# Who issues the softmax-sum transfers: ScalarE for 24 of 32 passes, with late loads spread and the orders laid out anew

## What was changed

- In passes 0 to 23 zrow, zout and zback are issued by ScalarE, in its own instruction order. Passes 24 to 30 stay with SyncE; pass 31 was with ScalarE before.
- zout's semaphore is split in two by parity of the pass.
- The broadcast load of the value bias in the lead-in is issued ahead of the seventh token load, once the second quarter of the K weights has landed; before, it came after the tenth token load.
- At the start of tile 3 the load of bp comes first; the residual rows 0 to 3 wait for exponentials 5, 11, 17 and 23 of the tile, the row bf for the 31st, and the loads of the feed-forward weights start eight exponentials earlier.
- The model that lays out the orders gets new landing times, one shared stream that transfers pass through one after another, and new weights of urgency and pace; so the order of every engine differs.

```diff
-LANDS = {"token": 10.6, "feature": 3.0, "zrow": 3.6, "zout": 1.5, "zback": 6.1, "turn": 4.0, "store": 2.1,
-         "resid": 5.9, "bcol": 3.6}
+LANDS = {"token": 2.2, "feature": 0.8, "zrow": 1.7, "zout": 1.7, "zback": 2.5, "turn": 0.4, "store": 0.4,
+         "resid": 0.5, "bcol": 3.1, "biases": 0.5, "wp": 0.4, "wf": 0.4, "bf": 1.2}
+MOVES = {"token": 2.4, "feature": 1.4, "zrow": 0.15, "zout": 0.15, "zback": 1.4, "turn": 1.4, "store": 1.7,
+         "resid": 2.4, "biases": 2.4, "wp": 2.4, "wf": 2.5, "bf": 2.5}
...
-        job("pool", "wf", c, ("made", ("K", 7, 7)), ("exp", first - 24 + 5 * c))
-    job("sp", "bcol", 0, ("made", ("O", 3, 1)))
+        job("pool", "wf", c, ("made", ("K", 7, 7)), ("exp", first - 32 + 5 * c))
+    job("sp", "bcol", 0, ("made", ("O", 3, 1)), ("bf", 0))
...
+    job("sp", "biases", 0, ("made", ("V", 7, 2, 1)))
     for s in range(4):
-        job("sp", "resid", s, ("made", ("V", 7, 2, 1)))
+        job("sp", "resid", s, ("biases", 0), ("exp", first + 4 + 6 * s))
+    job("pool", "bf", 0, ("made", ("V", 7, 2, 1)), ("exp", first + 30))
...
-        by = "sp" if k < 31 else "act"
+        by = "sp" if 23 < k < 31 else "act"
         job(by, "zrow", k, ("ycopy", k), ("ycopyb", k))
...
-PACE = [0.713, 1.104, 0.774, 1.003]
-IDLE = [-0.01, 0.05, 0.01, 0.03]
+PACE = [0.84, 0.927, 0.704, 1.02]
+IDLE = [-0.02, 0.1, 0.06, 0.04]
...
-        land(k, x + us + lag)
+        ended[k] = x + us
+        if k[0] in MOVES and e != "act":
+            pipe = max(pipe, x + us) + MOVES[k[0]]
+            land(k, pipe + lag)
+        else:
+            land(k, x + us + lag)
...
-    sp.append((-389.5, "consts", 2))
+    sp.append((-393.2, "consts", 2))
...
             elif kind == "zback":
-                A.wait_ge(s_zout, 16 * (key + 1))
-                A.wait_ge(s_ynorm, 2 * key)
+                A.wait_ge(s_zout[key % 2], 16 * (key // 2 + 1))
+                if key > 0:
+                    A.wait_ge(s_ynorm, 2 * key)
                 A.dma_start(out=zb[:], in_=zscr_d[key].partition_broadcast(64)).then_inc(s_zback, 16)
...
             elif kind == "consts" and key == 2:
+                S.wait_ge(s_w["wk", 0, 1], 16)
                 S.dma_start(out=bvb[:], in_=bv_d[0].partition_broadcast(128)).then_inc(s_bv, 16)
...
             elif kind == "resid":
-                if key == 0:
+                if key < 4:
                     S.wait_ge(s_unit, UNIT_N["V", 7, 2, 1])
+                    S.wait_ge(s_exp, 2 * BASE[3] + 5 + 6 * key)
```

More of the change, by code:

```diff
@@ L219, in job_us @@
             "x1root": 0.9, "ln3": 0.74, "turn": 1.25, "fadd": 0.6, "fstat": 1.51, "froot": 0.9, "final": 1.34,
-            "finish": 0.68, "store": 0.4, "resid": 0.4, "ones": 0.2, "load": 0.6, "wp": 1.0, "wf": 1.0, "bcol": 0.9,
+            "finish": 0.68, "store": 0.4, "resid": 0.4, "ones": 0.2, "load": 0.6, "wp": 1.0, "wf": 1.0, "bf": 1.0, "biases": 0.5, "bcol": 0.9,
             "biasrow": 2.0, "brow": 3.0}[kind]
-LANDS = {"token": 10.6, "feature": 3.0, "zrow": 3.6, "zout": 1.5, "zback": 6.1, "turn": 4.0, "store": 2.1,
-         "resid": 5.9, "bcol": 3.6}
+LANDS = {"token": 2.2, "feature": 0.8, "zrow": 1.7, "zout": 1.7, "zback": 2.5, "turn": 0.4, "store": 0.4,
+         "resid": 0.5, "bcol": 3.1, "biases": 0.5, "wp": 0.4, "wf": 0.4, "bf": 1.2}
+MOVES = {"token": 2.4, "feature": 1.4, "zrow": 0.15, "zout": 0.15, "zback": 1.4, "turn": 1.4, "store": 1.7,
+         "resid": 2.4, "biases": 2.4, "wp": 2.4, "wf": 2.5, "bf": 2.5}
 LAG = {"pe": 0.37, "dve": 0.3, "act": 0.26, "pool": 0.17, "sp": 0.2}
@@ L245, in job @@
     def job(engine, kind, key, *after):
-        jobs[kind, key] = (engine, job_us(kind, key), LANDS.get(kind, LAG.get(engine, 0.0)) if engine == "sp" else LAG.get(engine, 0.0),
+        jobs[kind, key] = (engine, job_us(kind, key), LANDS.get(kind, LAG.get(engine, 0.0)) if engine != "pe" else LAG["pe"],
                            [a for a in after if a is not None])
@@ L333, in jobs_of @@
                 s = v[1]
-                job("dve", "zadd", v[1:], ("made", v), ("x1", s - 1) if s else None)
+                job("dve", "zadd", v[1:], ("made", v), ("x1", s - 1) if s else None, None if s else ("biases", 0))
                 if v[2]:
@@ L344, in jobs_of @@
                 s = v[1]
-                job("dve", "fadd", v[1:], ("made", v), ("final", s - 1) if s else None)
+                job("dve", "fadd", v[1:], ("made", v), ("final", s - 1) if s else None, None if s else ("bf", 0))
                 if v[2]:
@@ L414, in jobs_of @@
     return jobs, lead, fills, attention
[L417 to L423, removed]
-PACE = [0.713, 1.104, 0.774, 1.003]
-IDLE = [-0.01, 0.05, 0.01, 0.03]
+URGENT = {"ycopy": 3.6, "evict": 2.8, "exp": 0.2, "mask": 12.6, "bound": 5.9, "cmax": 3.0, "croot": 3.5,
+          "negc": -9.1, "zrow": -5.4, "zinv": -0.4, "zout": 17.9, "zback": 13.9, "rstd": 0.5, "final": 2.6,
+          "fadd": -6.2, "store": 3.5, "zstat": -4.1, "x1": -4.8, "resid": 10.4, "stats": -0.7, "weights": 9.5,
+          "turn": 8.1, "x1root": -9.1, "ln3": -8.0, "finish": -8.7, "zroot": -7.6, "zadd": 7.2, "xstat": 5.3,
+          "ones": -13.0, "square": 2.2, "feature": 4.4, "fstat": -0.7, "apply": 3.3, "ynorm": 0.6, "froot": -0.8,
+          "norm": 2.5, "token": 1.8, "load": -0.7, "brow": -2.8, "wf": 0.3, "bcol": -3.3, "biasrow": 5.8,
+          "ycopyb": 0.5, "wp": -8.8, "bf": -6.0, "biases": -4.0}
+PACE = [0.84, 0.927, 0.704, 1.02]
+IDLE = [-0.02, 0.1, 0.06, 0.04]
 SWITCH = 0.1
@@ L436, in lay_out @@
     open_ = {e: {} for e in free}
-    left, follow = {}, {}
+    left, follow, ended, pipe = {}, {}, {}, 0.0
     streams = [list(attention), lead + [x for f in fills for x in f]]
@@ L450, in settle @@
         engine, _, _, after = jobs[k]
-        x = max([landed[a] - (jobs[a][2] if a[0] == k[0] and a[0] not in ("unit", "pv") and a in jobs else 0.2 if
-                              a in jobs and jobs[a][0] == engine == "dve" else 0.0) for a in after], default=0.0)
+        x = max([ended[a] if a[0] == k[0] and a[0] not in ("unit", "pv") and a in ended else landed[a] - (
+            0.2 if a in jobs and jobs[a][0] == engine == "dve" else 0.0) for a in after], default=0.0)
         if engine is None:
@@ L552, in make_order @@
     pool.append((-399.0, "load", 1))
-    pool.append((landed["made", ("V", 7, 2, 1)] + 0.5, "bf", 0))
-    sp.append((landed["made", ("V", 7, 2, 1)] + 0.5, "biases", 0))
     return [sorted(q, key=lambda item: item[0]) for q in (pe, dve, act, pool, sp)]
@@ L766, in build_nc @@
     s_zinv = sem("s_zinv")
-    s_zout = sem("s_zout")
+    s_zout = [sem(f"s_zout{i}") for i in range(2)]
     s_zback = sem("s_zback")
@@ L1536, in scalar_engine @@
                 A.dma_start(out=zscr_d[key].rearrange("(p f) -> p f", p=128),
-                            in_=zi[:, key % 2, :]).then_inc(s_zout, 16)
+                            in_=zi[:, key % 2, :]).then_inc(s_zout[key % 2], 16)
             elif kind == "zback":
-                A.wait_ge(s_zout, 16 * (key + 1))
-                A.wait_ge(s_ynorm, 2 * key)
+                A.wait_ge(s_zout[key % 2], 16 * (key // 2 + 1))
+                if key > 0:
+                    A.wait_ge(s_ynorm, 2 * key)
                 A.dma_start(out=zb[:], in_=zscr_d[key].partition_broadcast(64)).then_inc(s_zback, 16)
@@ L1647, in pool_engine @@
                 G.wait_ge(s_unit, UNIT_N["K", 7, 7])
-                G.wait_ge(s_exp, 2 * BASE[3] - 23 + 5 * key)
+                G.wait_ge(s_exp, 2 * BASE[3] - 31 + 5 * key)
                 G.indirect_dma_start(out=wfb[:, key, :], out_offset=None, in_=wf_d,
@@ L1653, in pool_engine @@
                 G.wait_ge(s_unit, UNIT_N["V", 7, 2, 1])
+                G.wait_ge(s_exp, 2 * BASE[3] + 31)
                 G.indirect_dma_start(out=bfb[:], out_offset=None, in_=bf_d,
@@ L1705, in sync_engine @@
                 S.dma_start(out=zscr_d[key].rearrange("(p f) -> p f", p=128),
-                            in_=zi[:, key % 2, :]).then_inc(s_zout, 16)
+                            in_=zi[:, key % 2, :]).then_inc(s_zout[key % 2], 16)
             elif kind == "zback":
-                S.wait_ge(s_zout, 16 * (key + 1))
+                S.wait_ge(s_zout[key % 2], 16 * (key // 2 + 1))
                 if key > 0:
```

## What the kernel has to compute

```python
def attn(x):                       # x: (4, 4096, 1024), 16 heads of 64
    q, k, v = heads(x @ Wq + bq), heads(x @ Wk + bk), heads(x @ Wv + bv)
    att = einsum('bhtd,bhsd->bhts', q, k) / 8
    att = where(causal and column % 4 != 3, att, -inf)
    return merge(softmax(att) @ v) @ Wp + bp

def ffn(x):                        # one of 8 matrices, picked by argmax(log_softmax(logits) + gumbel(u))
    return x @ W[idx] + b[idx]

x = x + layernorm(attn(layernorm(x)))
x = x + layernorm(ffn(layernorm(x)))
```

## The kernel as it stood

| | us |
|---|---|
| median of 3 runs | 739.63 (737.73 to 740.94) |
| the profiled execution | 736.16 |
| its span, slowest core (core 6) | 735.0 |
| spans of the eight cores | 725.6 to 735.0 |
| TensorE busy | 653.9 (89%) |
| ScalarE busy | 517.3 (70%) |
| DVE busy | 416.8 (57%) |
| GpSimd busy | 194.2 (26%) |
| share of the last-ending chain: TensorE, ScalarE, DVE, DMA | 61%, 13%, 7%, 7% |

### Profiler output for the unedited kernel

One profiled execution on the slowest core, in us unless ns is written; L12 is line 12 of the kernel. 1 busy time (PEld: TensorE's weight loads), 2 busy tenths in 40 slices (PEclk: granted clock), 3 DMA queues, 4 the chain that ended last, 5 costly groups with the idle time before them and its releaser, 6 DMA issues.

```text
span 735.0 us, 17657 instructions; the slowest of 8 cores (725.6 to 735.0 us)
## 1 busy us (share of the span) xinstructions
PE 653.9 (89%) x5678; PEld 356.2 (48%) x5691; DVE 416.8 (57%) x744; ACT 517.3 (70%) x600; POOL 194.2 (26%) x367
## 2 busy tenths in 40 slices
PE   1697889999879989999999999799999999999955
PEld 1353334454445555555655655355555555555422
DVE  4353655758757544533333333375766867677496
ACT  3333255334569888779998998698899898899246
POOL 1101232324524331111222213433531331331200
PEclk9998999999999999999999999999999999999978
DMA  8999265775657240220212213832233232222314
GB/s 201 140 217 186 71 131 145 173 144 130 109 139 150 75 97 16 46 44 7 55 31 44 45 31 55 219 63 71 62 99 90 72 101 87 88 88 88 130 30 143
DMA packets 82470, 71.91 MB, mean 98 GB/s; under 512 B 61776, under 2 KB 68176, under 8 KB 82384
## 3 DMA queue, kind: packets, MB, share of 16 engines
q1 hardware_dynamic: 73088, 59.38, 31.7%
q0 software_dynamic: 8928, 11.14, 10.3%
q10 hardware_dynamic: 368, 0.27, 0.1%
HBM read 60.66 MB, written 8.52 MB: 94 GB/s over the span
## 4 chain that ended last, share of the span: by engine, by line
PE 61%; ACT 13%; DVE 7%; issue 7%; DMA 7%; POOL 4%; ACTq 0%; DVEq 0%; SPq 0%; POOLq 0%
PE pj L893 19%; PE yab L1019 16%; ACT Pr L1451 11%; PE pj L938 11%; PE sps L961 6%; DMA wkb<-wk 3%; PE yab L938 3%; POOL Pr L1598 2%; DMA bpb<-bp 2%; PE sps L963 2%; DMA zr<-yev 1%; PE sps L1070 1%; DVE lnst L1099 1%; PE sps L1031 1%; DVE lnst L1100 1%
## 5 line engine op out<-in xcount | busy, mean ns | idle before, releaser
L1451 ACT ACTIVATE Pr<-sps,negc 128x1024 bf16<-128x1024 f32 (+1 forms) x416 | 428.9, 1081 | 90.3 <-PE sps L963 86.5
L1019 PE MATMUL yab<-Pr,Vsb 64*65 64x512 bf16 (+3 forms) x1900 | 266.4, 344 | 14.3 <-POOL Pr L1598 7.3
L1019 PEld LDWEIGHTS yab<-Pr,Vsb 64*65 64x65 bf16 x1900 | 117.3, 107 | 105.3 <-issue 56.9
L961 PE MATMUL sps<-QY,Ksb 64*128 64x512 bf16 (+2 forms) x480 | 153.3, 341 | 2.8 <-ACT Pr L1451 1.6
L963 PE MATMUL sps<-QY,Ksb 64*128 64x512 bf16 (+2 forms) x480 | 153.8, 342 | 0.0
L1598 POOL TENSOR_TENSOR Pr<-Pr,mk_sb 128x172 bf16<-128x172 bf16 x192 | 102.3, 551 | 146.1 <-ACT Pr L1451 144.6
L961 PEld LDWEIGHTS sps<-QY,Ksb 64*128 64x128 bf16 x480 | 44.4, 94 | 43.3 <-issue 17.4
L893 PE MATMUL pj<-wpb,QY 64*128 64x512 bf16 x384 | 58.5, 382 | 4.4 <-DVE zf L1235 3.5
L1125 DVE TENSOR_TENSOR Vsb<-pj,bvb 128x512 bf16<-128x512 f32 x44 | 29.1, 685 | 44.1 <-PE pj L893 36.4
L1223 DVE TENSOR_TENSOR QY<-yev,zb 64x512 bf16<-64x512 f32 x64 | 44.8, 700 | 14.5 <-DMA zb<-zscr 13.4
L963 PEld LDWEIGHTS sps<-QY,Ksb 64*128 64x128 bf16 x480 | 44.4, 94 | 1.7
(11 more groups left out here) (190 smaller groups left out, 885.4 us busy)
## 6 DMA issues: line engine op xcount, KB each, us to landing
xin<-xkv SPq DMA_DIRECT2D x21, 512.0 KB, 4.5
xr<-xq SPq DMA_DIRECT2D x16, 512.0 KB, 3.3
zb<-zscr SPq DMA_DIRECT2D x31, 256.0 KB
xin<-xq SPq DMA_DIRECT2D x12, 512.0 KB, 5.7
out<-xr SPq DMA_DIRECT2D x12, 512.0 KB, 2.7
wkb<-wk POOLq DMA_DIRECT2D x4, 512.0 KB, 11.9
wvb<-wv POOLq DMA_DIRECT2D x4, 512.0 KB, 7.8
wqb<-wq POOLq DMA_DIRECT2D x4, 512.0 KB, 14.9
```

The lines of the kernel that those rows point to most:

```text
L961: PE.matmul(sps[s % 2][:, 0, off:off + w], Ksb[0:64, g, hp, kc:kc + 128], QY[0:64, t, hp, n0:n0 + w], start=True, stop=True, tile_position ...
L1019: mm = PE.matmul(yab[0:65, 512 * hd + n0:512 * hd + n0 + w], Vsb[64 * row:64 * row + 64, c, 65 * h:65 * h + 65], Pr[64 * row:64 * row + 64 ...
L1451: A.activation(out=Pr[:, s % 4, :, 0:wide], in_=sps[s % 2][:, :, 0:wide], func=AF.Exp, bias=negc[:, k:k + 1], scale=0.125).then_inc(s_exp, 1)
```

## A guess before measuring

TensorE was taken to bound the kernel wherever nothing starves it, with ScalarE close behind. Two healed stalls gain 9 us, ScalarE costs 4, so minus 5 us gives 734.5 us, range 725 to 745.

## Timing with the edit

The edit cost 1.9% of the run time.

The changed kernel takes 752.4 us (751.3 to 754.3) where the kernel before, run again beside it, takes 738.7: 1.9% slower, ratio 1.0189 with a 95% interval of 1.0147 to 1.0230. The profiled execution took 753.0 us; its slowest core is core 0 with a span of 751.5 us.

The account below looks back on a forecast made before the run.

Parts of the forecast that it names:

- two stalls healed: Near 201 us and at the start of tile 3, small transfers starve TensorE; healing both was to gain 9 us.
- cost of 4 for ScalarE: Tile 2: ScalarE issues three transfers a pass, up to 12 us against 11 free, and its exponentials may wait; 4 us charged.
- first stall: Near 201 us DVE idles 6.79 us before a reciprocal needing zrow; ScalarE's queue was to give 4 us plus 1 of clock.
- second stall: Start of tile 3: bp's load holds DVE 7.85 us; loading bp first was to give some 3 us plus 1 of clock.
- strongest way to a slower kernel: Tiles 1 and 2: ScalarE limits, 16 passes lose 1 us each against 9 gained, about 747 us; chance of slower 0.24.

## Review

### Why the prediction was wrong

**The sign and the size.** Forecast were 734.5 us, 5 us faster; measured were 752.4 against 738.7, 13.7 us slower, outside the range of 725 to 745. The forecast was a sum of two stalls healed (minus 9) and a cost of 4 for ScalarE, which issues the transfers and waits whenever the chain is later than its order supposes. The step that failed is this cost: it was charged for ScalarE in tile 2 alone and had no term for the new order of every other engine, which the diff announces. The runs showed about 11 us for chain links that stand too early in the new orders, on DVE as well as on ScalarE. On the other side, the 5 of the 9 us that were to come from the first stall did not come when only the issuer was moved.

**The main cause.** The new orders place the links of the softmax-sum chain too early. With reciprocal, zout, zback and normalization of passes 0 to 23 put 2 to 5 us later in the orders, and nothing else altered, the changed kernel took 741.1 us instead of 752.4: 0.4% (0.1 to 0.8%) slower than the kernel before, instead of 1.9%. That shows early placement as the cause of about 11 of the 13.7 us. In the median of the cores TensorE is idle for 74.8 us in the kernel before, 86.7 in the changed one and 78.5 with the chain later.

The links are early measured against the landings. The change's model lets zrow land 1.7 us and zback 2.5 us after their issue has ended (before: 3.6 and 6.1); with the half microsecond of issue that is 2.2 and 3.0. In tile 0 of the changed kernel the profile says, from issue to landing (minimum, median, maximum), first zrow, then zback:

```profile
L1540 ACTq DMA_DIRECT2D zr<-yev x8: 497/500/569, 101.9 to 223.3; - x8
...
DMA to landing us min/median/max: 2.0/3.0/5.5
```

```profile
L1549 ACTq DMA_DIRECT2D zb<-zscr x7: 462/462/476, 109.7 to 219.8; - x7
...
DMA to landing us min/median/max: 3.3/4.3/7.5
```

Each engine runs its list in order, so an engine that reaches a link too early stands there with exponentials, evictions and token work behind it: DVE in front of zback (72.7 us in all on the slowest core, before 13.4; with the chain later 35.0), ScalarE in front of links that need a reciprocal or a zout (13.8 us in all in the median of the cores, before none). Tile 0 is 16 us longer than before on the median core and tile 1 is 5 shorter. Most of that is work moved from one to the other and stays with the chain later (tile 0 116.8 us instead of 121.9, before 106.0); of the time that came back, 7 us lie in tiles 0 and 1 and 4 in tiles 2 and 3. The clock had a part: the granted TensorE clock was 1.2 instead of 2.4 GHz for 13.7 us of tile 0 on the median core of the changed kernel, for 6.0 before and for 6.4 with the chain later; on the slowest core of the changed kernel it was only 6.8, so there the time went into waiting and moved work.

Three things stay open. The first is which link costs most. With the normalizations alone moved, DVE's wait for zback fell to 17.4 us and the kernel was still 2.0% (1.2 to 2.8%) slower than before. With SyncE as issuer ScalarE did not stand for the chain at all, and the kernel took 755.6 us. So neither of these two waits sets the time alone. The one that follows the time best is DVE's wait for zrow, in front of the reciprocal: in the median of the cores 17.6 us before, 27.7 in the changed kernel, 25.4 and 28.4 in the two variants just named, and 12.7 with the whole chain later. Moving the reciprocal alone was not tried. The second is why the links stand early. That the short landing times placed them so is read from the diff, which alters urgencies and pace as well; giving two of the times back to the model and laying out anew gave only 746.8 us, with another interleaving of TensorE's work, so that part is argued and not shown. The third is whether the kernel before would gain from the same shift; it was not tried there, where ScalarE does not stand for the chain and DVE stands 13.4 us for zback.

**The first stall.** The prediction said that zrow on ScalarE's own queue would shrink to the latency of a small transfer and give 5 us back. In the kernel before with only these three transfers moved to ScalarE, tile 0 took 106.4 us against 106.0, and the zrow near 201 us still took 4.7 us to its reciprocal (it had taken 8.1). That stall was also the worst of eight: in the same pass the way from issue to reciprocal took 4.5 to 8.1 us on the cores of the kernel before, 5.5 in the median, and 4.7 to 7.9 us, 6.2 in the median, with the issuer moved. The landings of zrow in passes 0 to 7, over all cores, went from 3.3 us in the median and 8.0 at most to 2.7 and 7.8. The queue of SyncE was only a small part of the delay; the DMA engines were busy 0.64 of that tile with tokens and transposes. The Trainium skill, page "DMA: Bandwidth & Descriptors", section "Issuing engines are not separate DMA queues", says that transfers issued from the scalar, sync or gpsimd engine run on the same 16 DMA engines and interleave there. The trace agrees in so far as the longest landing stayed and the median moved by 0.6 us.

**The second stall.** The prediction gave 4 us for a load of bp that comes first, ahead of the residual rows. The mechanism was right: the first add of tile 3 waited for no transfer, and TensorE worked 24.40 of 25 us there at full clock (before 20.41 at 0.93). Passes 22 to 24 together took 67.4 us instead of 70.1 on the median core, so 2.7 us were gained. They were given back at once: pass 25 took 30.4 us instead of 25.5, and 30.3 to 30.6 in every kernel with the new orders. On the slowest core the row bf, which now waits for the 31st exponential of the tile, holds GpSimd and then DVE's first add of the feed-forward part, as the timeline of the changed kernel shows:

```profile
521.69 1.06 POOL L1663 DMA_INDIRECT bfb<-bf,gidx  x1 [5.40 <-ACT Pr L1458]
...
526.73 1.29 DVE L1285 TENSOR_TENSOR ff<-pj,bfb 128x512 f32<-128x512 f32 x2 [1.91 <-DMA bfb<-bf,gidx]
```

On the slowest cores pass 25 grew by 5.9 us; TensorE executed 258 matmuls there instead of 234 and was busy 4.1 us longer, and it was idle for 1.8 us more. That speaks for moved work as the larger part, but neither was tried by itself.

**ScalarE's issue.** Charged were 4 us, in tile 2. The kernel before with only these transfers moved to ScalarE took 744.9 us, 1.05% (0.70 to 1.41%) or about 7 us more: the mechanism is there, the size was too small and the place was mostly another. Tile 1 grew by 3.7 us and tile 2 by 1.8 on the median core, and ScalarE stood 6.3 us in front of chain links, before not at all. Under the new orders the same move shows no cost: with SyncE as issuer the changed kernel took 755.6 us, with ScalarE 752.4. As its strongest way to a slower kernel the prediction named exponentials blocked by the chain, in tiles 1 and 2 with a full ScalarE, at about 747 us. That was of the right kind, but ScalarE did not fill up, DVE stood as well, and more than half of the loss lies in tiles 0 and 1 together; in tile 0 ScalarE is busy 51 of 122 us and merely stands.

**What was not counted.** The value bias ahead of the seventh token load goes with an end of pass 0 that is 3 us earlier (101.1 us against 104.1). It stands in all kernels with the new orders, with either issuer, and was not tried by itself.

### What to carry to other kernels

Where every engine runs a fixed list, a place in it that is a few microseconds too early for a transfer is not a small error: each engine that meets the transfer early holds everything behind it. Look at the long landings of the busy stage, not those of the quiet one, and leave slack of some microseconds in front of each link; here 2 to 5 us of slack brought about 11 us back, while giving the layout model two longer times brought about half of that. Before pricing a stall, look at the same place on the other cores: the 8 us of the slowest core were 5.5 in the median. When a diff changes the numbers that an order is made from, price the new order as a term of its own. And when a large wait is removed and the time stays, look at the other links of the same chain, on every engine, before dropping the theory.

### What the runs showed of the hardware that was not expected

The 4 KB zrow, from ScalarE's queue, which held only the chain's own transfers there, landed in 2.0 us in the median of passes 8 to 23 of the changed kernel, at most 4.5, over all cores; on the slowest core the DMA engines were busy 0.19 to 0.24 in that time. In passes 0 to 7, with the DMA engines busy 0.70 in tile 0, it took 3.3 us in the median and 9.4 at most. In the kernel before, from SyncE's queue among the token loads, the medians were the same, 2.0 and 3.3 us. A queue of its own did not shield the small transfer in the busy tile.
